# One lead rule for all drives of a Mamba scan on GpSimd, in place of one per step

### What does this kernel compute?

```python
def step(h, ins):
    d_t, B_t, C_t, u_t = ins
    dA = jnp.exp(d_t[:, :, None] * A)
    h = h * dA + (d_t * u_t)[:, :, None] * B_t[:, None, :]
    y_t = jnp.einsum('bdn,bn->bd', h, C_t)
    return (h, y_t)
...
x = x + ga * _L0_attn_ref(h, ...)
h = _layernorm(x, axis=-1) * (1 + cb) + sb
x = x + gb * _L0_ffn_ref(h, L0_ffn_router_w, L0_ffn_w1, L0_ffn_w2)
```

### What does the change do?

Every step of the table now has the entry "3". hc_done counts finished products, so the wait `hc_done >= t - 3 - 1` is met when the product of step t - 5 is done, the fourth back from the newest one (t - 1) whose scan came before drive t is needed. With the entry "1" it was the product of step t - 3, with "2" that of t - 4; seven steps (2 to 6, 14, 15) had no such wait. The wait for the scan of step t - 4 stays for all.

```diff
-BESIDE = {0: "3", 1: "2", 7: "1", 8: "1", 9: "3", 10: "1", 11: "1", 12: "3", 13: "3", 16: "1", 17: "2", 18: "1", 19: "3", 20: "1", 21: "3", 22: "1", 23: "3", 24: "3", 25: "1", 26: "2", 27: "1", 28: "3", 29: "3", 30: "1", 31: "3"}
+BESIDE = {s: "3" for s in range(32)}
```

### What does the profiler show before the change?

One profiled execution on the slowest core, in us unless ns is written; L12 is line 12 of the kernel. 1 busy time (PEld: TensorE's weight loads), 2 busy tenths in 40 slices (PEclk: granted clock), 3 DMA queues, 4 the chain that ended last, 5 costly groups with the idle time before them and its releaser, 6 DMA issues.

```text
span 1285.5 us, 16751 instructions
## 1 busy us (share of the span) xinstructions
PE 962.1 (75%) x5088; PEld 692.6 (54%) x5088; DVE 1100.9 (86%) x1166; ACT 877.5 (68%) x1284; POOL 776.0 (60%) x354
## 2 busy tenths in 40 slices
PE   6676657778776987778786786778877797766768
PEld 4365444646555564646545464565645566454546
DVE  1779799879989798898898798897998979999933
ACT  5574647868676884968668685877848687685523
POOL 0585685656775575756765658665768558567510
PEclk9777769989889998889998898898987899998889
DMA  4254343334244342533333332443325334344300
GB/s 176 69 159 117 112 146 109 105 127 125 89 154 117 102 130 79 168 96 121 114 108 122 123 116 93 123 130 116 122 76 176 96 101 141 111 123 134 87 17 9
DMA packets 78444, 146.01 MB, mean 114 GB/s; under 512 B 8880, under 2 KB 8880, under 8 KB 78256
## 3 DMA queue, kind: packets, MB, share of 16 engines
q1 hardware_dynamic: 78384, 145.34, 36.8%
HBM read 142.16 MB, written 3.15 MB: 113 GB/s over the span
## 4 chain that ended last, share of the span: by engine, by line
DVE 27%; issue 27%; PE 22%; ACT 20%; DVEq 1%; DMA 1%; POOL 1%; ACTq 0%; SPq 0%; POOLq 0%
DVE hc L901 14%; PE bank L348 7%; ACT decay L673 6%; DVE state L893 6%; ACT L673 4%; PE bank L442 4%; PE yT L399 3%; DVE acc L966 3%; PE bank L433 2%; PE decay L433 1%; PE bank L407 1%; ACT szT L616 1%; ACT g L728 1%; ACT xn L698 1%; PE bank L381 1%
## 5 line engine op out<-in xcount | busy, mean ns | idle before, releaser
L1089 POOL TENSOR_TENSOR drive<-du,b_sb 128x1024 f32<-128x1024 f32 x256 | 682.0, 2686 | 357.6 <-DVE hc L901 303.6
L893 DVE TENSOR_TENSOR_SCAN state<-decay,drive 128x1024 f32<-128x1024 f32 x256 | 585.4, 2287 | 70.0 <-ACT decay L673 33.7
L901 DVE TENSOR_TENSOR hc<-state,c_sb 128x1024 f32<-128x1024 f32 x256 | 401.0, 1567 | 38.6 <-PE yT L399 37.8
L673 ACT ACTIVATE decay<-delta,amat 128x510 f32<-128x510 f32 x512 | 330.5, 681 | 138.0 <-DVE state L893 137.0
L399 PE MATMUL yT<-wt,hc 128*128 128x128 f32 x2048 | 294.6, 303 | 98.7 <-DVE hc L901 98.5
L399 PEld LDWEIGHTS yT<-wt,hc 128*128 128x128 f32 x2048 | 268.7, 159 | 133.2 <-DVE hc L901 106.6
L348 PE MATMUL bank<-hT,wconv 128*128 128x512 f32 x256 | 141.6, 715 | 4.7 <-ACT y L681 4.7
L433 PE MATMUL bank<-h2T,wt 128*128 128x512 f32 x224 | 117.2, 635 | 37.1 <-DVE acc L964 21.7
L442 PE MATMUL bank<-wt,g 128*128 128x128 f32 x960 | 122.4, 285 | 25.7 <-ACT g L728 23.0
L442 PEld LDWEIGHTS bank<-wt,g 128*128 128x128 f32 x960 | 115.9, 199 | 42.0 <-ACT g L728 34.8
L348 PEld LDWEIGHTS bank<-hT,wconv 128*128 128x128 f32 x256 | 58.8, 237 | 78.8 <-issue 71.3
(11 more groups left out here) (138 smaller groups left out, 1029.7 us busy)
## 6 DMA issues: line engine op xcount, KB each, us to landing
b_sb<-bc_rows SPq DMA_DIRECT2D x256, 256.0 KB, 3.4
c_sb<-bc_rows SPq DMA_DIRECT2D x256, 256.0 KB, 3.6
wt<-wpack SPq DMA_DIRECT2D x1, 2304.0 KB, 12.2
x_in<-x_l SPq DMA_DIRECT2D x8, 256.0 KB, 4.2
x<-x_l SPq DMA_DIRECT2D x8, 256.0 KB, 2.7
out_l<-acc SPq DMA_DIRECT2D x8, 256.0 KB, 5.2
bc_rows<-xdbl SPq DMA_DIRECT2D x16, 64.0 KB, 1.9
wt<-wpack SPq DMA_DIRECT2D x1, 966.0 KB, 6.8
```

The source lines that it names most:

```text
L673: nc.scalar.activation(seqs(decay, r)[:, k, :, here], delta[:, d, k, :].rearrange("p (b t) -> p b t", b=CB)[:, :, here], ACT.Exp, scale=am ...
L893: nc.vector.tensor_tensor_scan(state[:, n % SB, :][:, rng], decay[:, n % DRING, :][:, rng], drive[:, r, :][:, rng], 0.0, ALU.mult, ALU.add ...
L901: nc.vector.tensor_tensor(hc[:, n % HB].rearrange("p k (b t) -> p k b t", b=CB), seqs(state, n % SB), c_sb[:, n % CRING, :].rearrange("p ( ...
L1089: nc.gpsimd.tensor_tensor(seqs(drive, r), du[:, d].rearrange("p k (b t) -> p k b t", b=CB), b_sb[:, r, :].rearrange("p (b t) -> p b t", b= ...
```

### How fast was the old version?

| | before |
|---|---|
| median of 3 runs | 1286.88 us (1285.58 to 1291.25) |
| profiled execution | 1287.36 us |
| its span | 1285.5 us |
| VectorE busy | 1100.9 us (86%) |
| ScalarE busy | 877.5 us (68%) |
| GpSimd busy | 776.0 us (60%) |
| TensorE matmul busy | 962.1 us (75%) |

### What was expected?

VectorE bounds the steps, its products lengthened by collisions with drives. Of 3.0 us per chunk removed, 1.9 kept over seven chunks is 13 us: 1286.9 - 13 = 1274; predicted 1275 us, between 1260 and 1290.

### Faster or slower?

New time over old: 1.0145, so slower.

The change makes the kernel slower: 1303.9 us (median of 4 runs, 1303.18 to 1316.34) against 1287.8 us for the kernel before, measured beside it. The ratio is 1.0145, with a 95% interval of 1.008 to 1.021.

What follows compares the result with a forecast made beforehand.

Steps and rivals of the forecast that it cites:

- That VectorE bounds the steps and that a drive in progress holds a product: All steps: scan and product follow each other on VectorE; product 1.20 us alone, mean 1.567, 94 us too much from collisions.
- The collisions that the new rule removes: End of iteration: two products, 1.5 us too long each, come clear; 1.9 of 3.0 us per chunk kept, 13 us.
- The gain at product 0: At step 1: one more collision should go, but brings nothing, since scan 4 already waits 1.46 us for ScalarE.
- about six others remain, since they come after du, the norm's roots or finish, where GpSimd is late whatever the table says: Same chunk: about six further collisions stay after the change, as GpSimd is late there under any table.
- The way to the other side: After du or finish: early drives hit clear products, 1.5 us in each of 8 chunks, near 1299 us; slower: 0.13.
- a drive that starts with a scan does no harm: All steps: a drive that starts with a scan (2.29 us) ends with it, so it holds no product.

### Why was the prediction wrong?

The prediction said 1275 us and faster; the kernel took 1303.9 us, 1.45% above the kernel before. The main cause is the entry of step 18: drive 18 no longer waits for product 15, starts 0.14 us ahead of it and makes it 3.29 us long for 1.20 us. With that one entry put back the kernel took 1.0016 of the time before, for 1.0145.

**That VectorE bounds the steps and that a drive in progress holds a product: right.** A product of VectorE with the row of C takes 1.20 us alone and up to 3.3 us when a drive of GpSimd is in progress. In each kernel measured here other products were held or set free than in the kernel before.

**The collisions that the new rule removes: right in kind, too large in size.** The products of steps 0, 25 and 28 took 2.5 to 2.7 us before and 1.2 us after. The gain at product 0 was forecast as worth nothing, and scan 4 came at 17.28 us of its chunk for 17.36 us before. For products 25 and 28 the prediction kept 1.9 us of 3.0 us per chunk, 13 us. With the new rule in steps 25 to 31 alone the kernel took 0.9944 of the time before, 7 us less. Of the missing part the trace of that kernel shows two pieces: between scans 27 and 28 an expert's sum waits for TensorE, 0.73 us in four of six chunks and 2.1 us in the other two, and du now holds product 29 for 0.7 us (1.93 us for 1.20).

**The step that failed: "about six others remain, since they come after du, the norm's roots or finish, where GpSimd is late whatever the table says".** GpSimd is late there, but the table decides how many of the late drives follow each other without a stop, and so which products they hold. Before, five others were held in a chunk (products 6, 9, 14, 16 and 30). After, product 9 went from 2.95 us to 1.24 us, and products 3, 5, 7, 8, 15 and 29, all clear before, took 1.9 to 3.3 us on average. The prediction put the cost of these at nothing.

- The main cause is step 18. After du, which GpSimd computes in step 15, drives 16, 17 and 18 are due. Before, drive 18 waited for product 15 and came after it. With the one rule it is queued behind drive 17, starts 0.14 us ahead of product 15, and makes it 3.29 us long for 1.20 us. This entry alone, changed in the kernel before, made it slower by 1.51% (1.13% to 1.88%), part of it by a second collision, at product 18, that the whole change does not have. Put back alone in the kernel after, it brought the ratio to the kernel before from 1.0145 down to 1.0016.
- The second is step 7. Its drive came after product 4 before the change, and now starts within scan 4, as soon as its row of B has come by DMA, and holds product 3 in four of the eight chunks (2.35 us on average in chunks 2 to 7, for 1.20 us). The norm's statistics and roots come later, and the drives after them fall on product 5 too. Held again alone, it brought the ratio from 1.0145 to 1.0055; with the entries 8 to 11 as well, to 1.0038.
- With the entries of step 18 and of steps 7 to 11 put back and the one rule everywhere else, the kernel took 0.9946 of the time before. The gains of the rule are there; they are smaller than its two losses. They are no more than the rule gives in steps 25 to 31 alone (0.9944).

**How a late drive comes to hold a product.** The prediction did not follow what happens to a drive that is queued behind a late one. The late drive 17 stood inside product 14 for about 1 us and ended 0.10 us before product 15 started; drive 18, queued behind it, went first. A drive that waited by semaphore for its product started 0.04 us after the next scan instead, and the product behind that scan took 1.26 us. The Trainium skill, "SBUF — State Buffer", sections "SBUF: two separate sides" and "Who interferes with whom", states that a VectorE instruction with two inputs in SBUF contends with a GpSimd instruction that reads SBUF, and that whichever starts first holds the port to its end. The trace agrees where the drive started first: the product, both inputs in SBUF, waits for nearly the whole rest of the drive (3.29 us for 1.20 us), while the scan, whose decay is in PSUM, has a mean of 2.287 us before and after. It does not agree to the end of the drive: a drive whose recorded end lies 0.18 us behind the start of the product makes that product only 0.06 us longer.

**The way to the other side** was named: drives let go early after du or finish run into clear products. It was given a chance of 0.13 and 1299 us, from one more collision of 1.5 us per chunk and no gain left. It happened, at products 15 and 3. That 1299 is close to 1303.9 is in part luck: product 15 was held for 2.1 us and product 3 for 1.15 us on average, more than the one collision, and part of the gain was kept (a chunk is 3.47 us behind at scan 25 and 2.42 us at the next scan 0).

**Which collision counts.** With only step 18 put back, the products of the whole kernel took more time than after the change (411.7 us for 408.8 us), and yet it was faster, by 0.9% by the times and 1.3% by the ratios. Product 15 lies ahead of the gate of step 17, the VectorE product that takes the finished sum of a direction out of PSUM; TensorE's convolutions for the next chunk wait for the gate, and product 20 waits for TensorE behind them. The product that was held in its place, 17, lies behind the gate, where VectorE later waits for TensorE anyway, then 3.77 us for 5.04 us. From the end of the gate to product 20 it was 20.40 us after and 20.11 us with product 17 held.

**What was not the cause.** The prediction said that a drive that starts with a scan does no harm. Where every step is alike the product behind such a scan is about 0.06 us longer; that is 7.9 us in the kernel after for 1.5 us before. It may be a small cost, which no run here prices by itself, but the kernel with the stops of steps 7 to 11 and 18 put back still had 6.2 us of it and was faster than the kernel before. TensorE's granted clock doesn't explain the loss either: at 0.864 to 0.867 the kernel before took 1287.1 to 1291.0 us, and at 0.864 and 0.866 the kernel after took 1303.6 and 1303.2 us.

### What carries over to other kernels?

Where two engines block each other, don't count collisions: follow each one to the next wait, and weigh those ahead of a gate or a chain more than those that a later wait absorbs. A semaphore on the other engine's product costs a little lead, but it puts the next instruction behind that product; here a drive that ran free behind a late one started 0.14 us ahead of a product and held it for 2.1 us. A single rule in place of a tuned table is best tried piece by piece: here the rule gained 0.56% in steps 25 to 31, while one entry of the 32, changed alone, cost 1.5%.

### What was not expected of the hardware?

- Back-to-back drives follow each other without a gap (714.45, then 716.77, then 720.07 with 1 us spent in a product). Where drive 17 had stood in product 14, until 717.90, it ended 2.21 us later, while scan 16 started 0.10 us later and product 15 another 2.21 us after that. So the queued drive 18 was 0.14 us ahead. The product was held to 3.29 us in three cases alike: product 15 in the kernel after, product 15 with the entry of step 18 alone changed in the kernel before, and product 17 with that entry put back in the kernel after.
- By the recorded times a drive can end 0.18 us after a product has started (685.59 for 685.41), and the product takes 1.26 us for 1.20 us: it is not longer by the whole rest of the drive.
